# Graph layers on 8 cores: layer-1 logits as one product, the mask added on VectorE, and gate activations split by bank

### Which function is being tuned?

```python
# layer 0: three steps of a GRU over aggregated neighbours
for i in range(3):
    aggr = einsum('bst,bsd->btd', A, h @ weight[i])
    h = gru_cell(aggr, h)          # r, z, n gates, 256 wide
x = layernorm(x + h)
# layer 1: attention with 8 heads of 32
h = x @ proj_kernel + proj_bias                     # (b, n, 8, 32)
logit = lf[:, :, None, :] + ls[:, None, :, :]       # lf, ls: a number per node and head
logit = where(G == 1, leaky_relu(logit, 0.2), -9e15)
x = layernorm(x + softmax(logit, axis=2) @ h)
# layers 2 and 3: attention with one head, each again with a layer norm
```

### What was edited?

The two terms of a node and head are split into three bf16 parts each, as before, but now lie in rows 0 to 23 and 32 to 55 of `rows`; row 64 and on hold ones. VectorE writes, per graph, a block-diagonal `by_head` (24 rows by 8 heads by 128 columns) out of the second term's parts. One product of `rows` and `by_head` then gives four heads' logits. The mask is added by VectorE after the leaky ReLU, ahead of the row maximum. The GRU's activations are split in two: r and z (`gates_rz`) wait for the second gate's product, n's part (`gate_hn`) for the third; `pre`, `nn` and `dd` share buffers with `hn` and `tr`. The scheduler's tasks and leanings go along.

```diff
+            task("act", ("gates_rz", g, c), 720, of("pe", "gates_u", g, c, 1), of("dve", "biases"), *last)
+            task("act", ("gates_hn", g, c), 360, of("pe", "gates_u", g, c, GATES - 1), of("act", "gates_rz", g, c, lag=0))
...
-        tr, tz, hn, pre, nn, dd = ([sb(f"{n}_{c}", [P, TOK]) for c in range(KC)]
-                                   for n in ("tr", "tz", "hn", "pre", "nn", "dd"))
+        tr, tz, hn = ([sb(f"{n}_{c}", [P, TOK]) for c in range(KC)] for n in ("tr", "tz", "hn"))
+        pre, nn, dd = hn, tr, hn
...
+        by_head = per_stream("by_head", lambda n: [P, H, P], BF16)
...
-                if gate == GATES - 1:
+                if gate:
                     last.then_inc(gates_filled[c], 1)
...
                 if kind == "X" and layer == 1:
                     k, half = divmod(u, 2)
+                    pe.wait_ge(spread[s], nth(q, k, graphs=1))
                     row = rows[s][:, k, :]
-
-                    pe.matmul(bank[:], ident_b[:], neg1[p][:, g0 + k, :].unsqueeze(1).to_broadcast([P, HU, P]),
-                              start=True, stop=False, skip_group_check=True)
-                    pe.matmul(bank[:], row, sel16[:, HU * half:HU * (half + 1), :].rearrange("r a b -> r (a b)"),
-                              start=False, stop=False, skip_group_check=True)
-                    for h in range(HU):
-                        last = pe.matmul(bank[:, h * P:(h + 1) * P], sel16[:, H + HU * half + h, :], row,
-                                         start=False, stop=(h == HU - 1), skip_group_check=True)
-                    return last
+                    return pe.matmul(bank[:], row, by_head[s][:, HU * half:HU * (half + 1), :].rearrange("r a b -> r (a b)"), start=True, stop=True)
...
-                act.wait_ge(gates_filled[c], g + 1)
+                act.wait_ge(gates_filled[c], 2 * g + 1)
+                if g:
+
+                    act.wait_ge(h_ready[c], g)
                 act.activation(tr[c][:], bank3(gates_rz[c], 2)[:, 0, :], ACT.Tanh, bias=half_b[:, c:c + 1], scale=0.5)
+                act.activation(tz[c][:], bank3(gates_rz[c], 2)[:, 1, :], ACT.Tanh,
+                               bias=half_b[:, KC + c:KC + c + 1], scale=0.5).then_inc(z_ready[c], 1)
+
+            def gate_hn(g, c):
+                act.wait_ge(gates_filled[c], 2 * (g + 1))
                 act.activation(hn[c][:], bank3(gates_ih[c], 2)[:, 1, :], ACT.Identity,
                                bias=half_bh[:, 2 * KC + c:2 * KC + c + 1], scale=0.5).then_inc(r_hn_ready[c], 1)
-                if g:
-
-                    act.wait_ge(e_ready[c], g)
-                act.activation(tz[c][:], bank3(gates_rz[c], 2)[:, 1, :], ACT.Tanh,
-                               bias=half_b[:, KC + c:KC + c + 1], scale=0.5).then_inc(z_ready[c], 1)
...
+            def spread_heads(q, k):
+
+                s = STREAM[q]
+                if k:
+                    dve.wait_ge(att_filled[s], filled(q, at(q, 1, "X", 2 * k - 1)))
+                else:
+                    dve.wait_ge(*drained(q, at(q, 1, "R")))
+                side = slice(SIDE, SIDE + 3 * H)
+                dve.tensor_tensor(by_head[s][2 * SIDE:2 * SIDE + 3 * H], rows[s][side, k, :].unsqueeze(1).to_broadcast([3 * H, H, P]),
+                                  pick[side, :].unsqueeze(2).to_broadcast([3 * H, H, P]), ALU.mult).then_inc(spread[s], 1)
...
+                    if layer == 1:
+                        e = prob[s][u % 2][:, 0:w, :]
+                        mask = neg1[ITEMS[q][0]][:, ITEMS[q][1] + u // 2, :]
+                        settle(dve.tensor_tensor(e, e, mask.unsqueeze(1).to_broadcast([P, HU, P]), ALU.add))
                     dve.tensor_reduce(mtop[s][u % 2][:, 0:w], prob[s][u % 2][:, 0:w, :], AX.X, ALU.max, negate=True).then_inc(mtop_ready[s], 1)
```

More of the change, by code:

```diff
@@ L36 @@
 SLOPE = 0.2
+SIDE = 32
 EPS = 1e-5
@@ L107 @@
 FILL = 0.9
+SPREAD = 640
 SMALL_PRODUCT = 56
@@ L110 @@
 IDENT_READY = 1600
-LEAN = [[1849060, -783638, -6515738], [2535094, -2783905, -5768258], [-313736, 67244, -2168820], [-7035160, -520822, 2302105], [3816452, -6511932, -2603951], [-5834053, 2796377, -2453728], [1243313, 702122, 2404943], [-2659354, 1428812, 2228406], [-427301, -4355595, -3233944]]
-PAIR_LEAN = [-20024, 596435, -2109744, -2212246, -7189736, 2699971, -47706, -6363526]
+LEAN = [[-151124, -911156, -406663], [4625825, 1210269, -4043188], [-3271519, -3263394, -1851292], [1370699, 1326378, 7810095], [-1763384, -4660396, -236542], [285654, -7829580, 3459988], [4844074, 18867, -2116515], [-2050770, 11021154, -3759241], [3637238, 9669168, -7115433]]
+PAIR_LEAN = [2811398, -5692198, -3107282, -3844961, -3294105, -5357773, 3465607, -2440815]
 LOADS = (["wT_0", "wih_0", "wih_1", "wih_2", "xT_0", "vectors", "whh_0", "whh_1", "whh_2", "x_0", "adj_0", "xT_1", "x_1", "adj_1", "wT_1", "wT_2", "bias1"]
@@ L222, in tasks @@
                     if g:
-                        deps += [of("dve", "gates_u", g - 1, c), of("act", "gates_u", g - 1, c)]
+                        deps += [of("dve", "gates_u", g - 1, c), of("act", "gates_rz", g - 1, c)]
                         deps += [of("pe", "gates_h", g - 1, KC - 1, GATES - 1, lag=0)]
@@ L235, in tasks @@
             last = [of("dve", "gru", g - 1, c), of("act", "gru", g - 1, c, lag=0)] if g else []
-            task("act", ("gates_u", g, c), 1074, of("pe", "gates_u", g, c, GATES - 1), of("dve", "biases"), *last)
-            task("dve", ("gates_u", g, c), 800, of("act", "gates_u", g, c, lag=LAT - 358), *last[:1])
+            task("act", ("gates_rz", g, c), 720, of("pe", "gates_u", g, c, 1), of("dve", "biases"), *last)
+            task("act", ("gates_hn", g, c), 360, of("pe", "gates_u", g, c, GATES - 1), of("act", "gates_rz", g, c, lag=0))
+            task("dve", ("gates_u", g, c), 800, of("act", "gates_hn", g, c), *last[:1])
             task("act", ("gru", g, c), 400, of("dve", "gates_u", g, c))
@@ L293, in tasks @@
                 deps += [of("dve", "negs", p), att("act", (layer, "R", 0))]
+                if layer == 1:
+                    deps += [of("dve", "spread", q, u // 2)]
             if kind == "Y":
@@ L303, in tasks @@
                 deps += [att("dve", (2, "X", 0), 2)]
-            spent = {"T": cost(0, 218), "P": 748 if layer == 1 else 718, "R": cost(20, 56), "X": 690 if layer == 1 else cost(20, 168),
+            spent = {"T": cost(0, 218), "P": 748 if layer == 1 else 718, "R": cost(20, 56), "X": 225 if layer == 1 else cost(20, 168),
                      "Y": 436 if layer == 1 else cost(0, 109), "O": 660, "A": 218 if layer == 1 else cost(0, 432)}[kind]
@@ L322, in tasks @@
                 drain[b] = me("act")
+                if layer == 1:
+                    for k in range(n):
+                        task("dve", ("spread", q, k), SPREAD, me("act") if not k else of("pe", "att", q, POS[n][1, "X", 2 * k - 1], 0))
             elif kind == "X" and layer == 1:
                 task("act", part, 478, me("pe"))
-                task("dve", part, 600, me("act"))
+                task("dve", part, 1230, me("act"))
                 drain[b] = me("act")
@@ L385, in leaning @@
         return LEAN[q][CONTENT[ITEMS[q][2]][j][0] - 1]
-    if what in ("norm0", "apply0"):
+    if what in ("norm0", "apply0", "spread"):
         return LEAN[arg[0]][0]
-    if what in ("agg", "gates_h", "gates_u", "gru", "split", "turn"):
+    if what in ("agg", "gates_h", "gates_u", "gates_rz", "gates_hn", "gru", "split", "turn"):
         return PAIR_LEAN[SLOTS[arg[0]][0]]
@@ L483, in graph_layers @@
         ident_b = sb("ident_b", [P, P], BF16)
-        pick16 = sb("pick16", [6 * H, 2 * H])
+        pick = sb("pick", [P, H])
         pick2 = sb("pick2", [6, 2])
-        sel16 = sb("sel16", [P, 2 * H, P], BF16)
         sel2 = sb("sel2", [P, 2, P], BF16)
@@ L579, in graph_layers @@
             sems(n, NSTR) for n in ("att_filled", "xT_hi_ready", "parts_ready", "mtop_ready", "summed", "prob_ready"))
-        exp_ready, less_ready, y0_ready, added, normed, stored = (
-            sems(n, NSTR) for n in ("exp_ready", "less_ready", "y0_ready", "added", "normed", "stored"))
+        exp_ready, less_ready, spread, y0_ready, added, normed, stored = (
+            sems(n, NSTR) for n in ("exp_ready", "less_ready", "spread", "y0_ready", "added", "normed", "stored"))
         att_drained = [sems(f"att_drained_{s}", len(banks[s])) for s in range(NSTR)]
@@ L690, in _ @@
                 settle(pool.memset(parts[s][:], 0.0))
+                settle(pool.memset(rows[s][:], 1.0))
             def split_x(p):
@@ L749, in cut_terms @@
                 pool.wait_ge(*drained(q, at(q, layer, "P", n - 1)))
[L750 to L757, removed]
+                if layer == 1:
+                    sides = "p n (s h) -> p n s h"
+                    src = terms[s][:, 0:n, :].rearrange(sides, s=2)
+                    left = rest[s][:, 0:n, :].rearrange(sides, s=2)
```

(29 more changed lines are left out.)

### What did one profiled run look like?

How to read it: one execution, slowest core, us unless ns; L and a number is a source line. 1 busy time by engine, 2 the same in 40 slices (tenths; PEclk the granted TensorE clock), 3 DMA queues, 4 the chain that set the end, 5 groups by cost and what they waited for, 6 DMA issues and landing times.

```text
span 421.8 us, 9836 instructions; the slowest of 8 cores (419.2 to 421.8 us)
## 1 busy us (share of the span) xinstructions
PE 404.5 (96%) x3619; PEld 378.2 (90%) x3637; DVE 263.8 (63%) x676; ACT 272.4 (65%) x792; POOL 179.6 (43%) x425
## 2 busy tenths in 40 slices
PE   7999999999999999999999999999999999999993
PEld 6889999998889999999999899899999997888882
DVE  4676554458457565675655483948556576678864
ACT  2433544346896653664599765557687589998793
POOL 1022324345305753555544152474734333238575
PEclk9999999999999999999999999999999999999997
DMA  7840000022000000220000000000000000000002
GB/s 196 235 132 2 2 1 2 2 62 64 2 2 2 0 2 7 57 64 2 26 27 2 2 2 2 2 2 2 25 27 3 2 0 2 2 2 2 2 2 101
DMA packets 6815, 11.26 MB, mean 27 GB/s; under 512 B 880, under 2 KB 2288, under 8 KB 6768
## 3 DMA queue, kind: packets, MB, share of 16 engines
q1 hardware_dynamic: 6768, 10.63, 8.6%
HBM read 8.53 MB, written 2.10 MB: 25 GB/s over the span
## 4 chain that ended last, share of the span: by engine, by line
PE 69%; POOL 7%; DVE 7%; ACT 6%; DMA 5%; issue 3%; SPq 2%; POOLq 0%; DVEq 0%
PE gates_rz L785 9%; PE gates_rz L786 8%; PE gates_rz L787 8%; PE gates_ih L785 5%; PE gates_ih L787 4%; PE gates_ih L786 4%; PE node_bank L861 3%; PE att_bank L998 3%; DMA bias<-in_proj_b 3%; PE att_bank L1023 2%; PE node_bank L913 2%; PE att_bank L785 2%; PE att_bank L803 2%; PE att_bank L1006 2%; PE att_bank L975 2%
## 5 line engine op out<-in xcount | busy, mean ns | idle before, releaser
L706 POOL TENSOR_TENSOR dd<-h_feat,nn 128x256 f32<-128x256 f32 x48 | 35.9, 754 | 92.0 <-ACT nn L1071 91.9
L785 PE MATMUL gates_rz<-h_hi,whh_hi 128*128 128x256 f32 x192 | 57.9, 302 | 0.8 <-issue 0.8
L785 PE MATMUL gates_rz<-u_hi,wc_hi 128*128 128x256 f32 x192 | 57.0, 297 | 0.1
L1060 ACT ACTIVATE tr<-gates_rz,half_b 128x256 f32<-128x256 f32 x48 | 22.6, 470 | 49.6 <-PE gates_ih L787 49.2
L786 PE MATMUL gates_rz<-h_lo,whh_hi 128*128 128x256 f32 x192 | 53.7, 280 | 0.0
L787 PE MATMUL gates_rz<-h_hi,whh_lo 128*128 128x256 f32 x192 | 53.7, 280 | 0.0
L786 PE MATMUL gates_rz<-u_lo,wc_hi 128*128 128x256 f32 x192 | 53.6, 279 | 0.0
L787 PE MATMUL gates_rz<-u_hi,wc_lo 128*128 128x256 f32 x192 | 53.6, 279 | 0.0
L1100 ACT ACTIVATE prob<-prob,mtop 128x128 f32<-128x128 f32 x128 | 49.8, 399 | 2.0 <-DVE mtop L1309 1.6
L1309 DVE TENSOR_REDUCE mtop<-prob 128x4 f32<-128x512 f32 (+2 forms) x50 | 28.4, 571 | 27.4 <-ACT prob L1095 27.1
L1243 DVE SCALAR_TENSOR_TENSOR pre<-tr,hn 128x256 f32<-128x256 f32 x48 | 21.4, 446 | 37.9 <-ACT hn L1061 37.9
(11 more groups left out here) (243 smaller groups left out, 1305.8 us busy)
## 6 DMA issues: line engine op xcount, KB each, us to landing
h_feat<-in_xT SPq DMA_DIRECT2D x8, 256.0 KB, 6.0
x_in<-in_x SPq DMA_DIRECT2D x8, 256.0 KB, 6.8
out<-result SPq DMA_DIRECT2D x7, 256.0 KB, 2.0
adj_in<-in_adj SPq DMA_DIRECT2D x8, 128.0 KB, 6.6
y<-in_wT SPq DMA_DIRECT2D x2, 256.0 KB, 5.7
xn<-in_wih SPq DMA_DIRECT2D x2, 256.0 KB, 6.2
y<-in_whh SPq DMA_DIRECT2D x2, 256.0 KB, 7.2
below<-in_wih SPq DMA_DIRECT2D x1, 256.0 KB, 3.5
```

What stands on the lines that cost most here:

```text
L706: pool.tensor_tensor(dd[c][:], h_feat[r][:, c, :], nn[c][:], ALU.subtract).then_inc(d_ready[c], 1)
L785: pe.matmul(o, w_hi, x_hi, start=start, stop=False, skip_group_check=True)
L1060: act.activation(tr[c][:], bank3(gates_rz[c], 2)[:, 0, :], ACT.Tanh, bias=half_b[:, c:c + 1], scale=0.5)
```

### What were the times without the change?

| | before |
|---|---|
| time, median of 3 runs (range) | 423.34 us (423.21 to 423.46) |
| the profiled execution: time, span of its slowest core | 423.63 us, 421.8 us |
| granted TensorE clock, cores | 0.995 to 0.998 |
| PE (TensorE products) busy | 404.5 us, 96% |
| PEld (TensorE weight loads) busy | 378.2 us, 90% |
| DVE (VectorE) busy | 263.8 us, 63% |
| ACT (ScalarE) busy | 272.4 us, 65% |
| POOL (GpSimd) busy | 179.6 us, 43% |
| share of PE in the chain that ended last | 69% |

### What was predicted before the run?

The prediction took TensorE to bound the kernel for 300 us. It summed 423.3 - 12.0 (TensorE savings) + 4.3 (VectorE's work and start constants) - 0.5 (gate part) to about 415 us, 8 times in 10 between 410 and 420.

### Faster or slower?

Run time went up by 3.0%.

| | before | after |
|---|---|---|
| time, median of 4 runs (range) | 423.32 us (423.21 to 423.46) | 436.04 us (435.87 to 436.94) |
| PE busy | 404.5 us, 96% | 404.1 us, 93% |
| DVE busy | 263.8 us, 63% | 313.1 us, 72% |
| ACT busy | 272.4 us, 65% | 273.5 us, 63% |
| mean granted TensorE clock, cores | 0.995 to 0.998 | 0.984 to 0.995 |

The kernel became slower: 1.0305 times the time of before, 95% interval 1.0287 to 1.0323. The forecast was 415 us.

The account below looks back on a forecast made before the run.

Parts of the forecast that it names:

- 28 savings of 0.43 us: Half-graph logits before about 357 us: one product replaces three steps, 0.43 us less each, 12.0 us won nearly whole.
- the closing part: The end of the kernel, where ScalarE works without a gap: the last four of 32 savings bring nothing.
- VectorE's work fits, and gives back 4 us in all: 32 to 40 us more on VectorE, 63% to about 73% busy; 2 us lost in the steady part, 2 in the last graphs.
- the longer constants on VectorE at the start: At the start of the kernel, longer constants on VectorE cost 0.3 us or nothing.
- The gate part: In the GRU, earlier release of the r and z activations shortens a chain TensorE scarcely waits for: 0 to 1 us gained.
- The strongest way to a slower time: VectorE's longer blocks delay u_lo and both streams' softmax; savings become waits, closing part grows 3 us: 426 us; slower 0.07.

### Why was the prediction wrong?

**The main cause.** The change cost 12.7 us because VectorE's new work cost more than TensorE's saving brought, and because the order of work that came with the change was itself dearer. Taken one after the other on the chip: the new order with the old costs took 432.7 us, 9.4 more than before; the one product in place of three steps for a half-graph's logits brought it to 421.5 us, 11.2 less; the mask addition on VectorE, with an eighth of the spread (VectorE's write of the block-diagonal `by_head`), brought it to 424.9 us, 3.4 more; the whole spread brought it to 436.0 us, 11.2 more. The sizes belong to this sequence: parts that share a burst, a stretch in which a pair's layer-1 logits and softmax come, do not simply add.

**TensorE bounds the kernel for 300 us, so 28 savings of 0.43 us, 12.0 us, are won nearly whole: this step failed in the old order, and came near in the new one partly by luck.** In the order of before, with the work of those products left out and VectorE unchanged, the kernel took 422.1 us: 1.2 us came, and 2.9 us in the mean over the cores. A TensorE that is 99% busy with no filler products was taken as the only bound. But ScalarE's mean of 39 us in 50 hid the bursts: in the first it works 15 us without a gap, and when TensorE's work was cut there, TensorE idled and the chain of waits ran over ScalarE. TensorE's idle time in the three bursts ahead of 340 us rose by 4.2 us on one core; how much of the 10.8 us that did not come is due to ScalarE stays open, as no run relieved it. The count was off too: 23 half-graphs, 9.9 us, lie ahead of the GRU's last product at 348 us. In the new order, laid out for the short logits, the same saving was worth 11.2 us. That is close to the 12.0 forecast, but not by the forecast's path: on the one core compared, the GRU's last product came 8.4 us earlier than in that order with the old costs, and the closing part, in which the forecast gave the savings no worth, became 1.9 us shorter (74.3 to 72.4 us).

**VectorE's work fits, and gives back 4 us in all: this step failed by most.** It gave back 14.5 us, from 421.5 to 436.0. The mechanism had been named (longer chains, blocks that hold others back), its size was far too small. One part is the spread's price, estimated at 0.6 to 1.1 us from a copy with one input; it has two inputs and took 1.28 us. The 128x512 subtraction at 0.69 us, with two inputs, was the row to scale: twice its time is 1.4 us. The Trainium skill, "VectorE: DVE Perf Modes", section "The TRN2 errata", gives (N + 151) / 0.96 ns for an addition of two float32 tensors; an estimate by it for 1024 columns is 1224 ns, and the shortest spread on the slowest core, 1217 ns, agrees within 1%. The same page, section "The perf-mode tier table", has two bf16 inputs in a mode of twice the rate; here `pick` is float32, and no run shows the spread with a bf16 one. The other part is where the work falls. VectorE's share over the span rose only from 63 to 72%, but in one burst it stood at 4.83 of 5 us while TensorE dropped to 2.67; a wait of 2.9 us for one spread was the longest on that core. With the spread at 350, 749 and 1283 ns the kernel took 424.9, 428.7 and 436.0 us.

**The new order was left out of the sum.** The forecast priced the operations in the old order. The diff replaces the tuned leanings, and with them the order on every engine; with the old costs that order took 432.7 us. On a core without a fall of the clock ahead of the GRU's end, the GRU's last product came 6.7 us later, and the part behind it took 74 us in both orders. On the slowest core the granted clock was also at half from 45 to 50 us; in the profiled execution of the kernel before no core shows that. How all of the 9.4 us arise stays open. They hold the longer constants on VectorE at the start too, which the forecast put at 0.3 us and no run shows by themselves.

**The clock was left out too.** Behind some stretches in which TensorE waited, its granted clock dropped to half: 0.67 in the mean over 5 us, from 320 to 325 us, behind a wait of 2.9 us, with 0.21 us for a GRU product instead of 0.12. In the profiled executions the mean granted clock fell from 0.995 or more on every core to between 0.984 and 0.995, and the core at 0.985 ended 5 us behind the one at 0.995.

**The gate part is worth 0 to 1 us: near, with the other sign.** Splitting the GRU's activations alone, in the old order, took 423.8 us, 0.6 more than before.

**The strongest way to a slower time was the one that came**, VectorE's blocks holding back the softmax and turning savings into waits, with 426 us for it: right in kind, 10 us short, since it had neither the spread's true price nor the order's.

### What carries over to other kernels?

Before an engine that is 99% busy is relieved, look whether another is full beside it: read the busy time in stretches as short as the burst, not as means over 50 us. When work moves to an engine with spare time on average, price it in the burst where it lands and by a row with the same number of inputs. A fixed order laid out by assumed durations is part of a change: run it with the old costs, and each cost put back by itself, before the sum of the parts is believed.

### What did the runs show of the hardware?

The spread touches 24 partitions and the mask addition 128, yet a column costs about the same: 1217 ns at the least for the spread's 1024 columns, 659 at the least for the mask addition's 512. Both have one bf16 and one float32 input; the outputs differ (bf16 and float32). The few partitions brought no saving that shows. One program's cores, with the same work, ended 5 us apart, 429.1 to 434.1 us. The fastest had the highest granted clock, 0.995, and the slowest 0.985; between them the order is rough (0.984 with 433.3 us). In the profiled execution of the kernel before no core was below 0.995. The busy share does not show a halved clock: from 45 to 50 us of the new order with the old costs TensorE is busy for 5.00 of 5.00 us on two cores, with 45 products at a clock of 1.00 and 24 at 0.50.
